# Block-diagonal mixing weights: loaded whole by DMA during a recurrence, or expanded with a mask

**Trace summary.** One profiled execution on the slowest core, in us unless ns is written; L12 is line 12 of the kernel. 1 busy time (PEld: TensorE's weight loads), 2 busy tenths in 40 slices (PEclk: granted clock), 3 DMA queues, 4 the chain that ended last, 5 costly groups with the idle time before them and its releaser, 6 DMA issues. The chain is left out here.

```text
span 1111.0 us, 48581 instructions
## 1 busy us (share of the span) xinstructions
PE 1006.2 (91%) x21310; PEld 733.8 (66%) x21310; DVE 605.7 (55%) x2174; ACT 489.0 (44%) x1518; POOL 308.4 (28%) x710
## 2 busy tenths in 40 slices
PE   5999999898888897899999999999999998897898
PEld 4999867466666574666666666666666665864556
DVE  6444753589998435344444444445544544368541
ACT  1212554477777545344444444344444444044253
POOL 1000011378888210111111111233333333105320
PEclk9999999999999997899999999999999999579999
DMA  6600000000000001200000000000000000041101
GB/s 223 166 1 2 1 15 1 1 2 3 2 2 2 1 1 33 46 5 4 5 4 5 4 4 5 4 5 4 4 5 4 4 5 5 1 64 37 30 15 43
DMA packets 14139, 21.43 MB, mean 19 GB/s; under 512 B 9110, under 2 KB 11592, under 8 KB 13416
## 3 DMA queue, kind: packets, MB, share of 16 engines
q1 hardware_dynamic: 13172, 16.04, 6.0%
q10 hardware_dynamic: 756, 2.28, 0.5%
HBM read 14.97 MB, written 1.57 MB: 15 GB/s over the span
## 5 line engine op out<-in xcount | busy, mean ns | idle before, releaser
L1009 PE MATMUL bank<-gru_wx,x_norm_t 128*16 128x96 f32 x4096 | 155.1, 248 | 3.8 <-issue 3.8
L1123 DVE TENSOR_TENSOR scratch<-scratch,bank 128x96 f32<-128x96 f32 x256 | 65.0, 254 | 145.2 <-ACT scratch L1082 138.8
L1082 ACT ACTIVATE scratch<-bank 128x96 f32<-128x96 f32 x256 | 64.3, 251 | 180.2 <-PE bank L1015 180.2
L1015 PE MATMUL bank<-gru_wh,scratch 128*16 128x96 f32 x4096 | 136.5, 250 | 0.8 <-DVE scratch L1130 0.4
L1015 PE MATMUL bank<-gru_wh,work 128*16 128x96 f32 x4096 | 136.9, 250 | 0.0
L1015 PEld LDWEIGHTS bank<-gru_wh,scratch 128*16 128x16 f32 x4096 | 74.6, 95 | 61.5 <-DVE scratch L1130 58.3
L1130 DVE TENSOR_TENSOR scratch<-bank,work 96x64 f32<-96x64 f32 x256 | 56.4, 220 | 94.6 <-PE bank L1061 94.6
L1055 PE MATMUL bank<-pick,scratch 128*32 128x64 f32 x1536 | 80.3, 231 | 27.2 <-DVE scratch L1123 18.2
L1055 PEld LDWEIGHTS bank<-pick,scratch 128*32 128x32 f32 x1536 | 39.1, 108 | 91.9 <-DVE scratch L1123 91.4
L1009 PEld LDWEIGHTS bank<-gru_wx,x_norm_t 128*16 128x16 f32 x4096 | 96.0, 97 | 4.1 <-issue 4.1
L1015 PEld LDWEIGHTS bank<-gru_wh,work 128*16 128x16 f32 x4096 | 78.0, 96 | 25.6 <-issue 0.5
(11 more groups left out here) (149 smaller groups left out, 1938.8 us busy)
## 6 DMA issues: line engine op xcount, KB each, us to landing
arena<-in_mix_b SPq DMA_DIRECT2D x8, 216.0 KB, 9.2
arena<-arena SPq DMA_DIRECT2D x36, 48.0 KB
arena<-in_x_nat ACTq DMA_DIRECT2D x4, 384.0 KB, 4.8
x<-in_x_win SPq DMA_DIRECT2D x1, 1536.0 KB
out_x<-x SPq DMA_DIRECT2D x8, 192.0 KB, 1.9
arena<-in_blank SPq DMA_DIRECT2D x5, 288.0 KB, 6.0
mix_w<-in_mix_w SPq DMA_DIRECT2D x1, 1296.0 KB, 12.9
gru_wih<-in_gru_wih SPq DMA_DIRECT2D x2, 432.0 KB, 5.0
```

The lines of the kernel that those rows point to most:

```text
L1009: pe.matmul(out[32 * c:32 * c + IMAGES, :], x_norm_t[:, s if c < 2 else TOK - 1 - s, :], gru_wx[:, c, gate * C:(gate + 1) * C], start=True ...
L1015: op = pe.matmul(out[32 * c:32 * c + IMAGES, :], state[:, c, :], gru_wh[:, c, gate * C:(gate + 1) * C], start=start, stop=stop, skip_group ...
L1082: act.activation(reset, R_PS, ACT.Sigmoid).then_inc(factors_ready, 1)
L1123: dve.tensor_tensor(gated, reset, N_PS, ALU.mult).then_inc(gated_ready, 1)
```

**Old kernel.**

| what | us |
|---|---|
| time, median of 3 runs (1112.57 to 1115.05) | 1113.66 |
| profiled execution, its own time | 1112.74 |
| its span | 1111.0 |
| SyncE's wait for the end of the recurrence | 498.9 |
| busy: TensorE / VectorE / ScalarE / GpSimd | 1006.2 / 605.7 / 489.0 / 308.4 |
| granted TensorE clock, mean (1 is full) | 0.972 |
| median landing of a store of 192 KB (out_x) | 1.9 |

**Task.**

```python
xn = layernorm(x)
xf = rfft2(xn, axes=(1, 2), norm='ortho').reshape(B, 16, 9, NB, BS)     # NB = 8 blocks of BS = 12 channels
o1 = einsum('bhwni,hwnio->bhwno', xf, w1c) + b1c                        # complex, one 12x12 block per frequency and n
o1 = complex(relu(o1.real), relu(o1.imag)).reshape(B, 16, 9, C)
xs = irfft2(o1, s=(16, 16), axes=(1, 2), norm='ortho')
hdn = gelu(layernorm(xs) @ mlp_w1 + mlp_b1)
return xs + residual + (hdn @ mlp_w2 + mlp_b2)
```

**Patch.** The matrices are laid out whole by the host: 97 rows (96 channels and the bias) by 144 frequencies by 2 by 96, 10.7 MB. They come in 72 pieces of 149 KB: 52 during the recurrence, one each time four more saved states have been counted, 18 behind the recurrence, two more when the output product is done. To make room, weights and buffers that only earlier layers use are put into one tile, dead_early. The spectrum gets a 97th row (a one in its middle plane), which multiplies the bias row. The mask product, the copy of the spectrum, the bias product, the bias loads and the clearing of unused rows go, and with them the filler matmuls (keep_clock) at the head of the mixing block.

```diff
+        dead_early = sb("dead_early", [P, 9 * MIX_COLS])
-        mix_w = sb("mix_w", [C, FREQS, 2, BS])
...
             @block.sync          # recurrence
             def _(sp):
-                for pad, parts in pads:
-                    width = pad.shape[1] // parts
-                    for q in range(parts):
-                        sp.dma_start(pad[:, q * width:(q + 1) * width], A["blank"][:, 0:width]).then_inc(cleared, 16)
-                sp.wait_ge(cleared, 16 * sum(parts for _, parts in pads))
+                sp.dma_start(spec_all[C:C + 1, :], A["plane_one"]).then_inc(cleared, 16)
+                for n in range(FREE_IN_RECURRENCE):
+                    sp.wait_ge(saved, 4 * (n + 1))
+                    load_mix(sp, n, mix_loaded[0])
+                sp.wait_ge(cleared, 16)
+                sp.wait_ge(mix_loaded[0], 16 * FREE_IN_RECURRENCE)
...
             @block.sync          # output product of the recurrence
             def _(sp):
+                for n in range(FREE_IN_RECURRENCE, FREE_BEHIND_STATES + 2):
+                    load_mix(sp, n, mix_loaded[1])
+                sp.wait_ge(out_done, IMAGES)
+                for n in range(FREE_BEHIND_STATES + 2, len(mix_place)):
+                    load_mix(sp, n, mix_loaded[1])
                 sp.wait_ge(loaded["mix"], counts["mix"])
...
             @block.sync          # forward transform
             def _(sp):
-                parts = CORNERS * 2
-                for r in range(parts):
-                    sp.dma_start(mix_out[r * IMAGES:(r + 1) * IMAGES, :],
-                                 bass.AP(A["mix_b"].tensor, r * mix_out.shape[1], [[0, IMAGES], [1, mix_out.shape[1]]])).then_inc(bias_loaded, 16)
-                sp.wait_ge(bias_loaded, 16 * parts)
+                sp.wait_ge(mix_loaded[1], 16 * (len(mix_place) - FREE_IN_RECURRENCE))
...
-            @block.gpsimd        # mixing
-            def _(pool):
-                def step(k, turn, live):
-                    if live(0) and turn == 2:
-                        at_least(pool, mix_done, k - 2)
-                        set_blocks(pool, k, turn).then_inc(w_ready[turn], 3)
-                pipeline(pool, steps, 2, step, turns=3)
...
             @block.vector
             def _(dve):
-                def step(k, turn, live):
-                    if live(0) and turn < 2:
-                        at_least(dve, mix_done, k - 2)
-                        set_blocks(dve, k, turn).then_inc(w_ready[turn], 3)
-                pipeline(dve, steps, 2, step, turns=3)
...
             @block.tensor
             def _(pe):
-                keep_clock(pe, bank[7], zeros)
-
-                def step(k, turn, live):
-                    if live(1):
-                        i, j = k - 1, (turn - 1) % 3
-                        pe.wait_ge(w_ready[j], i + 3 - j)
-                        pe.wait_ge(spec_ready, i + 1)
-                        at_least(pe, relu_done, i - 2)
-
-                        pe.matmul(MIX_BANK[j][:, 0:step_cols], ident[:, :], mix_out[:, bass.ds(i * step_cols, step_cols)],
-                                  start=True, stop=False, skip_group_check=True)
...
+                for k in range(steps):
+                    at_least(pe, relu_done, k - 2)
+                    for r in range(ROUNDS):
+                        for q in range(2):
+                            for g in range(CORNERS):
+                                f = r * CORNERS + g
+                                at = (k * FSTEP + f) * PLANES + (1 - q) * IMAGES
+                                op = pe.matmul(MIX_BANK[k % 3][g * 2 * IMAGES:(g + 1) * 2 * IMAGES, r * C:(r + 1) * C],
+                                               spec_all[0:C + 1, at:at + 2 * IMAGES],
+                                               mix_place[k * PIECES + f // 2][:, (f % 2 * 2 + q) * C:(f % 2 * 2 + q + 1) * C],
+                                               start=(q == 0), stop=(q == 1), skip_group_check=True)
+                    op.then_inc(mix_done, 1)
...
             @block.scalar
             def _(act):
-                        act.activation(spec_step[:, turn, :], spec_all[:, bass.ds(k * FSTEP * PLANES, FSTEP * PLANES)], ACT.Copy)\
-                           .then_inc(spec_ready, 1)
...
+                for k in range(steps):
+                    act.wait_ge(mix_done, k + 1)
+                    act.activation(mix_out[:, k * step_cols:(k + 1) * step_cols], MIX_BANK[k % 3][:, 0:step_cols], ACT.Relu)\
+                       .then_inc(relu_done, 1)
```

More of the change, by code:

```diff
@@ L141, in build @@
         v_exp = arena[:, 0:4 * 2 * PAIRS * 2 * HD].rearrange("p (j v) -> p j v", j=4)
-        mix_out = arena[:, 11536:11536 + FREQS // CORNERS * C]
-        x_spat = arena[:, 11536:11536 + TILES * C].rearrange("p (t c) -> p t c", c=C)
+        mix_out = arena[:, 11520:11520 + FREQS // CORNERS * C]
+        x_spat = arena[:, 11520:11520 + TILES * C].rearrange("p (t c) -> p t c", c=C)
         x_norm_t = sb("x_norm_t", [P, TOK, IMAGES])
@@ L148, in build, with early @@
         pick = sb("pick", [P, CHAINS * IMAGES])
-        ema = sb("ema", [P, 2, 2, P])
+        MIX_COLS = FSTEP * 2 * C
+        dead_early = sb("dead_early", [P, 9 * MIX_COLS])
+        taken = [0]
+        def early(n):
+            taken[0] += n
+            return dead_early[:, taken[0] - n:taken[0]]
+        ema = early(2 * 2 * P).rearrange("p (a b n) -> p a b n", a=2, b=2)
         dft = sb("dft", [P, HALVES, SPEC])
-        idft = sb("idft", [P, SPLITS, HALVES, P])
+        idft = sb("idft", [C, SPLITS, HALVES, P])
         slot_mask = sb("slot_mask", [P, SLOTS])
         win_mask = sb("win_mask", [P, 2])
-        block_mask = sb("block_mask", [C, NB])
         cols = sb("cols", [C, NCOLS])
@@ L157, in build @@
         b2_rows = sb("b2_rows", [P, 3, C])
-        conv_in = sb("conv_in", [P, 3, INNER])
-        conv_k = sb("conv_k", [P, PASSES, INNER])
-        conv_w = sb("conv_w", [P, PASSES, INNER])
+        conv_in = early(3 * INNER).rearrange("p (a i) -> p a i", i=INNER)
+        conv_k = early(PASSES * INNER).rearrange("p (a i) -> p a i", i=INNER)
+        conv_w = early(PASSES * INNER).rearrange("p (a i) -> p a i", i=INNER)
         conv_out = sb("conv_out", [C + 1, 2, C])
[L163 to L172, removed]
+        up_w = [early(HIDDEN)[0:C, :], early(HIDDEN)[0:C, :], sb("up_w2", [C, HIDDEN])[:, :]]
+        down_w = [early(HK * C).rearrange("p (k c) -> p k c", c=C) for _ in range(2)] + [sb("down_w2", [P, HK, C])[:, :, :]]
+        qkv_w = early(3 * C)
+        proj_w = early(2 * C).rearrange("p (k c) -> p k c", c=C)
+        bias_raw = early(WIN * HEADS).rearrange("p (m h) -> p m h", h=HEADS)
+        bias = early(WIN * HEADS).rearrange("p (h m) -> p h m", m=WIN)
+        gru_in = early(2 * C)[0:C, :].rearrange("p (k c) -> p k c", c=C)
+        gru_wih = early(2 * CHAINS * GATES)[0:C, :].rearrange("p (k j g) -> p k j g", k=2, g=GATES)
+        gru_w = sb("gru_w", [P, 2 * CHAINS * GATES])
+        gru_wx, gru_wh = (gru_w[:, q * CHAINS * GATES:(q + 1) * CHAINS * GATES].rearrange("p (j g) -> p j g", g=GATES) for q in range(2))
         gru_z = sb("gru_z", [P, 2, C])
         gru_out = sb("gru_out", [P, 2, C])
-        mix_w = sb("mix_w", [C, FREQS, 2, BS])
         stats = Stats(sb, "stats")
@@ L179, in build @@
         rows = [x_rows[:, j, :].rearrange("p (t c) -> p t c", c=C) for j in range(2)]
-        h_cols = sb("h_cols", [P, 2, BANK])
+        h_cols = early(2 * BANK).rearrange("p (j n) -> p j n", j=2)
         work = sb("work", [P, 2, 1728])
@@ L256, in _ @@
                                                   ("L3_conv_mlp_w1", "L3_conv_mlp_w2", "L3_conv_mlp_b2"))):
-                    load(sp, "mlp", mlp_w1[:, j, :], A[w1])
-                    load(sp, "mlp", mlp_w2[:, j, :, :], A[w2].rearrange("(k p) c -> p k c", p=P))
+                    load(sp, "mlp", up_w[j], A[w1])
+                    load(sp, "mlp", down_w[j], A[w2].rearrange("(k p) c -> p k c", p=P))
                     load(sp, "mlp", b2_rows[:, j, :], bass.AP(A[b2].tensor, 0, [[0, P], [1, C]]))
@@ L284, in _ @@
                 load(sp, "mix", idft[:, :, :, :], A["idft"])
-                load(sp, "mix", block_mask[:, :], A["block_mask"])
-                load(sp, "mix", mix_w[:, :, :, :], A["mix_w"])
                 sp.wait_ge(loaded["out"], counts["out"])
@@ L579, in step @@
                                 at_least(pe, act_done, HK * (i - 1) + q + 1)
-                                pe.matmul(H_BANK[q][:, :], mlp_w1[:, layer, q * P:(q + 1) * P], h_cols[0:C, j, :],
+                                pe.matmul(H_BANK[q][:, :], up_w[layer][:, q * P:(q + 1) * P], h_cols[0:C, j, :],
                                           start=True, stop=True).then_inc(up_done, 1)
@@ L588, in step @@
                                 for q in range(HK):
-                                    op = pe.matmul(acc, hidden[:, j, q, h * P:(h + 1) * P], mlp_w2[:, layer, q, :],
```

(49 more changed lines are left out.)

**Forecast.** Mask products bound the mixing; issuing the 36 moves takes over. The first inverse copy comes 16 us earlier, less 2 to 3 us for a half clock, taking 1113.66 us to 1100 us, range 1092 to 1107.

**Effect.** Slower: a run takes 5.6% more time than it did.

The changed kernel takes 1176.44 us (median of 4, 1172.72 to 1177.78) against 1113.12 us before: ratio 1.0563, 95% interval 1.0532 to 1.0594. It is 63 us slower where 14 us less were forecast.

The account below looks back on a forecast made before the run.

Parts of the forecast that it names:

- The traffic of 10.7 MB: Matrix loads, spread over the recurrence of 499 us and its next stages, should hold nothing up.
- The strongest way to the other side: Load traffic lengthens the recurrence's chain of small operations by 5%, 25 us; kernel ends at 1123 us; chance of slower 0.06.
- the 2 to 3 us of clock: Start of the inverse products: a half clock after TensorE's idling costs 2 to 3 us.
- The products with the mask: Mixing before the change: they bound it, one taking VectorE about 2.36 us, with GpSimd doing every third.
- the issue of the 36 moves: Mixing, SyncE's queue into o_freq: takes over as the bound at 1.29 us a step, 23.2 us for 18 pairs.
- the 18 steps: Mixing on TensorE: could run in about 13.5 us, 0.65 us and a gap of 0.1 us each.
- The first inverse result: End of the mixing: first inverse product copied at about 1030.4 instead of 1046.56, 16 us less.
- the landing of the last move: Mixing, after the last issue into o_freq: about 1.9 us, so the last split arrives at 1029.5.
- TensorE would idle for 5 us: Ahead of the last split: about 5 us idle lowers the granted clock, costing the inverse products 2 to 3 us.

**Why the prediction was wrong.**

The main cause: each of the 72 pieces was loaded by a DMA of 97 rows, and such a DMA ran on one of the 16 DMA engines. Behind the recurrence a piece of 145.5 KB took 6.03 us, the DMA share was 0.07, and the traffic 25 GB/s. Twenty pieces come behind the recurrence. Each of their issues from the third on took 5.6 to 6.4 us on SyncE, where the issues of such pieces in the recurrence, into an empty queue, took 0.22 us. The forward transform starts when the block with these issues has ended: 109.3 us from the start of the output product where it had been 29.5 us. With each piece split into 96 rows and one row the kernel took 1096.45 us, and with 112 rows, 15% more bytes in as many DMAs, 1096.61 us, both 1.3% faster than the kernel before (1110.92 us in that series). So it is the number of rows, and neither the volume nor the number or place of the loads.

What other numbers of rows would do was not run, nor was the change with the late issues kept out of the block that the forward transform waits for; as their data ended only at 1066 us, and the mixing could have begun at about 997 us (944.7 plus 29.5 and 22.8), a mixing that waits for all of them would by estimate still have waited some 69 us.

The Trainium skill, page "DMA: Bandwidth & Descriptors", section "Why a DMA increments its semaphore by 16 and not by 1", gives a rule: the number of engines is the largest one up to 16 that divides the size of the slowest dimension longer than 1 on both sides of the transfer. By it 97, a prime, has one engine, and 96 and 112 have sixteen; the DMA shares agree (0.07 with 97 rows, 0.90 with 112), and so do the three times.

The steps of the prediction:

- "The traffic of 10.7 MB is spread over the recurrence of 499 us and its next stages and should hold nothing up." This is the step that failed. It set a volume against a stretch of time and asked neither what one DMA of this shape takes nor how much of the traffic comes late. For the 52 pieces in the recurrence it held even so, with little to spare: one every 7.8 us, about 7 us of one engine each, and with the 20 late pieces left out the kernel took 1095.91 us. The 20 late ones needed 121 us (20 times 6.03) where the output product gave 29; 80 us of it showed, and the last 12 fell into the forward transform.
- The strongest way to the other side was named as a longer chain in the recurrence. The recurrence did not get longer; it ended 6.2 us earlier. The loss was behind it, in a wait that the prediction had not priced. (The 1123 us given for that case also left out the 2 to 3 us of clock that the forecast had just added.)
- The products with the mask bounded the mixing, and the issue of the 36 moves would take over, 1.29 us a step. This was right: 23.79 us for 36 issues without a gap where 23.2 us were forecast. TensorE took 16.7 us for the 18 steps and not 13.5, with four pauses of 0.5 to 1.2 us in which it waited for nothing that the profile shows; it did not set the time.
- The first inverse result would be copied 16 us earlier, less 2 to 3 us of clock. The mixing up to that copy shrank from 43.4 to 30.1 us, 13.3 us. Measured from the start of the mixing, that copy came after 30.1 us where 27.3 were forecast. Half of the miss is the landing of the last move, put at 1.9 us from a store of another shape: from the end of the last issue at 1101.83 to the next matmul at 1105.13 it is 3.3 us here. The issues took 0.6 us more, and the step from that matmul to the copy 1.7 us at half clock in place of 0.9. While the moves are issued without a gap, the DMA share rises to 0.65 (1092 to 1101 us, from 0.33 between 1080 and 1092 us) at 74 to 78 GB/s.
- TensorE would idle for 5 us ahead of the last split, the granted clock would fall, and that would cost 2 to 3 us. It idled for 5.17 us, the clock went from 1.00 to 0.50, and the part behind it was 2.5 us longer than before. This was right too: with 112 rows and filler matmuls in this wait the clock stayed at 1.00, and the inverse products behind it took 10.59 us in place of 12.65 with 112 rows alone.
- What was left out: the clearing of unused rows at the head of the recurrence. In the kernel before it filled the DMA engines, and TensorE stood for 3.83 us in the fourth step and then ran at half clock. Spreading these eight DMAs over the recurrence, with nothing else changed, took the kernel before from 1110.92 to 1107.52 us.

The forecast of 1100 us was thus near what the change gives once its loads use all engines (1096.5 us), and 76 us off for the change as it was made. Even that nearness is in part luck: 14 us less were forecast and 14.3 to 14.5 less measured with the loads repaired, but 3.4 us of these are the clearing, which the forecast did not have.

**What to carry to other kernels.**

Before a load is called hidden, price one DMA of its shape and count those that come behind the stage that should hide them. A bias row appended to 96 rows makes 97, and with 97 rows a piece held SyncE's queue for 6.03 us where with 112 rows it held it for 0.46; pad the rows (112 here) or load the odd row by itself. A mean DMA share of about 1/16 and a flat traffic while a queue is waiting are the mark of it. Long issues hold up more than the data does: everything behind the end of their block waits for them. Large clearing loads at the head of a tight chain of small operations are better spread over it.

**What the runs showed of the hardware that was not expected.**

- A DMA of 97 rows of 1,536 bytes moved 25 GB/s at a DMA share of 0.07; DMAs of 112 such rows moved 268 GB/s at 0.90.
- Once two such DMAs are under way, the next one of the same queue is not merely late in landing, its issue on SyncE takes long. Of the 20 behind the recurrence the first issue took 0.23 us, the second 0.71 us, and the others 5.6 to 6.4 us, about as long as one transfer; with 112 rows an issue took 0.46 us.
- Eight DMAs of 192 to 288 KB issued together (DMA share 0.95, 201 GB/s) were followed by a stop of TensorE of 3.83 us that no semaphore explains. No instruction packet came from 442 to 450 us, where three came with the DMAs spread, and then the window shows no stop.
- Behind the recurrence the granted clock stood at 0.50 from 945 to 972 us in the kernel after, although TensorE was busy without a gap with the output product (matmuls of 96 columns, weight loads of 128). With 112 rows a piece, where matmuls of 512 columns with zeros follow at 975.17 us, it was 0.50 from 975 to 979 us and 0.95 from 979 to 983 us.
